# Experts: four pairs' results kept on chip and added by products with 0/1 matrices; the sum arrays read back in another order

### What does this kernel compute?

```python
CAP = 2 * (T * K // E)                      # 48 places per expert
topk_w, topk_ids = _grouped_topk(router_logits, bias)
...
buf = jnp.zeros((E, CAP + 1, H), x.dtype).at[se, slot].set(x[tok])[:, :CAP]
h = jax.nn.silu(jnp.einsum('ech,ehf->ecf', buf, w_gate)) * jnp.einsum('ech,ehf->ecf', buf, w_up)
out = jnp.einsum('ecf,efh->ech', h, w_down)
gathered = out[se, jnp.minimum(pos, CAP - 1)] * valid.astype(x.dtype)[:, None]
...
return jax.ops.segment_sum(gathered * w, tok, num_segments=Tn)
...
return (y + shared).reshape(orig_shape)
```

### What was edited?

The results of pairs 28 to 31 are copied into an SBUF tile and are not scattered. For each of the four pairs VectorE builds a 0/1 matrix of 112 rows by 2048 tokens, in four comparisons of 512 columns each, after the copies of pairs 20 to 27; it marks which token a row belongs to. TensorE multiplies these with the kept results (64 products of 256 columns, in f32) into the PSUM banks in which the identity products then add arrays 2 and 3. The reads of arrays 0 and 1 are issued as soon as the even scatters have landed and are interleaved with those of arrays 2 and 3; VectorE adds array 1 to array 0 a quarter at a time, just before its use. The filler products ahead of the sums (`keep_busy`) go from five to two.

```diff
@@ -1377,6 +1377,7 @@
     ROWS = N + P
     ARRAYS = 4
     NW, EARLY, LATE = 12, 5, 8
+    KEPT = 4
     GB = 4
     GROUPS = B // GB
     PARTS = 8
@@ -2016,7 +2017,10 @@
             psi = lambda name, shape: inner.enter_context(nc.psum_tensor(f"moe_{name}", shape, F32))
             NX, USED = 16, SLOTS + CAP
             rows_of = (slice(0, SLOTS), slice(SLOTS, USED))
-            gathered = sbi("gathered", [P, NX, W])
+            KEPT, SCATTERED = moe.KEPT, PAIRS - moe.KEPT
+            SHIFT = B * D - (NX - KEPT) * W
+            gathered_home = sbi("gathered_home", [P, SHIFT + NX * W])
+            gathered = gathered_home[:, SHIFT:].rearrange("p (q w) -> p q w", w=W)
             xgT = sbi("xgT", [P, 2, DH, USED])
             gate2, h2, hT2 = sbi("gate2", [P, 2, F]), sbi("h2", [P, 2, F]), sbi("hT2", [F, 2, USED])
             y2 = sbi("y2", [P, 4, D])
@@ -2028,9 +2032,15 @@
             scattered = [sem("scattered0"), sem("scattered1")]
             NG, QB = 8, B // 8
             by_seq = lambda ap: ap.rearrange("p (b d) -> p b d", b=B)
-            gathered_flat = gathered[:].rearrange("p q w -> p (q w)")
             w_flat = w_gu[:].rearrange("p n k c f -> p (n k c f)")
-            part = [keep["x_tok"], by_seq(keep["xT"][:].rearrange("p c t -> p (c t)")), by_seq(gathered_flat[:, 0:B * D]), by_seq(w_flat[:, 0:B * D])]
+            part = [keep["x_tok"], by_seq(keep["xT"][:].rearrange("p c t -> p (c t)")), by_seq(gathered_home[:, 0:B * D]), by_seq(w_flat[:, 0:B * D])]
+            merged_flat, places = latent.merged_home[:], latent.keys[:].rearrange("p b t -> p (b t)")
+            by_half = lambda lo, hi: (lo.rearrange("p b e -> p (b e)"), hi.rearrange("p b e -> p (b e)"))
+            halves_of = lambda whole: (whole[:, 0:N // 2], whole[:, N // 2:N])
+            place_of = [halves_of(merged_flat[:, 0:N]), halves_of(merged_flat[:, N:2 * N]), by_half(moe.order_key[:], moe.exp_logits), halves_of(places)]
+            kept_rows, places_loaded, kept_set, marked = sbi("kept_rows", [P, KEPT]), sem("places_loaded"), sem("kept_set"), sem("marked")
+            kept_y = moe.weights.rearrange("p b e -> p (b e)").rearrange("p (k d) -> p k d", d=D)
+            MARK_FROM, PIECES, PIECE = PAIRS - KEPT - 8, 4, N // 4
             sums_ps = [t[:, k, 0:2 * D].rearrange("p (b d) -> p b d", d=D) for t in (xgT_ps, gu_ps, hT_ps, y_ps) for k in range(2)]
             HALVES = 4
             quarter = lambda h: slice(h * B // HALVES, (h + 1) * B // HALVES)
@@ -2047,16 +2057,15 @@
                 for q in range(HOMES, PAIRS):
                     sp.wait_ge(y_ready, q - HOMES + 1)
                     load_experts(sp, q)
-                sp.wait_ge(scattered[0], 16 * PAIRS // 2)
-                for h in range(HALVES // 2):
-                    for k in range(2):
-                        sp.dma_start(part[k][:, quarter(h)], moe.array(k)[:, quarter(h)]).then_inc(first_loaded[h], 16)
-                sp.wait_ge(scattered[1], 16 * PAIRS // 2)
-                for g in range(NG // 2):
-                    sp.dma_start(part[2][:, group(g)], moe.array(2)[:, group(g)]).then_inc(parts_loaded[g], 16)
-                for h in range(HALVES // 2, HALVES):
-                    sp.dma_start(part[0][:, quarter(h)], moe.array(0)[:, quarter(h)]).then_inc(first_loaded[h], 16)
-                for g in range(NG // 2, NG):
+                sp.wait_ge(y_ready, PAIRS - HOMES + 5)
+                sp.dma_start(places, io["moe_places"].unsqueeze(0).to_broadcast([P, N])).then_inc(places_loaded, 16)
+                sp.wait_ge(scattered[0], 16 * SCATTERED // 2)
+                for g in range(NG):
+                    if g % 2 == 0:
+                        h = g // 2
+                        sp.dma_start(part[0][:, quarter(h)], moe.array(0)[:, quarter(h)]).then_inc(first_loaded[h], 16)
+                    if g == 0:
+                        sp.wait_ge(scattered[1], 16 * SCATTERED // 2)
                     sp.dma_start(part[2][:, group(g)], moe.array(2)[:, group(g)]).then_inc(parts_loaded[g], 16)
                 for g in range(NG):
                     sp.wait_ge(normed, g + 1)
@@ -2073,7 +2082,7 @@
                             pool.wait_ge(x_gathered[q % 8], 16 * (q // 8))
                         need(pool, h2_ready, q - NX + 1)
                         nc.gpsimd.indirect_dma_start(gathered[0:USED, q % NX, :], None, table, bass.IndirectOffsetOnAxis(ap=rows[0:USED, q:q + 1], axis=0)).then_inc(x_gathered[q % 8], 16)
-                    if q >= AHEAD:
+                    if AHEAD <= q < SCATTERED + AHEAD:
                         s = q - AHEAD
                         pool.wait_ge(y_copied, s + 1)
                         need(pool, scattered[s % 2], 16 * (s // 2))
@@ -2089,7 +2098,7 @@
                 def first_stage(q):
                     if q > 1:
                         pe.wait_ge(xT_copied, q - 1)
-                    keep_busy(nc, xgT_ps[:, q % 2, :], keep["ident"][:], keep["xT"][:, 0, 0:512], 1 if q else 2)
+                    keep_busy(nc, xgT_ps[:, q % 2, :], keep["ident"][:], moe.keys[:, 0:512], 1 if q else 2)
                     pe.wait_ge(x_gathered[q % 8], 16 * (q // 8 + 1))
                     for c in range(DH):
                         ins = nc.tensor.transpose(xgT_ps[:, q % 2, c * USED:(c + 1) * USED], gathered[0:USED, q % NX, c * P:(c + 1) * P], keep["ident"][0:USED, 0:USED])
@@ -2131,13 +2140,19 @@
                         down(q - 3)
 
                 pe.wait_ge(xT_copied, PAIRS)
-                keep_busy(nc, xgT_ps[:, 1, :], keep["ident"][0:F, :], w_dn[:, 0].rearrange("p k d -> p (k d)"), 5)
                 pe.wait_ge(hT_copied, PAIRS)
+                pe.wait_ge(marked, PIECES * KEPT)
+                pe.wait_ge(y_copied, PAIRS - 1)
+                keep_busy(nc, xgT_ps[:, 1, :], keep["ident"][:], moe.keys[:, 0:512], 2)
                 pe.wait_ge(y_copied, PAIRS)
                 for g in range(NG):
+                    for i in range(QB):
+                        for k in range(KEPT):
+                            nc.tensor.matmul(sums_ps[g][:, i, :], place_of[k][g // (NG // 2)][0:USED, bass.ts((g * QB + i) % (B // 2), T)], kept_y[0:USED, k, :],
+                                             start=(i == 0 and k == 0), stop=False)
                     pe.wait_ge(parts_loaded[g], 32)
                     for k in range(2, 4):
-                        ins = nc.tensor.matmul(sums_ps[g], keep["ident"][:], part[k][:, group(g)], start=(k == 2), stop=(k == 3))
+                        ins = nc.tensor.matmul(sums_ps[g], keep["ident"][:], part[k][:, group(g)], start=False, stop=(k == 3))
                     ins.then_inc(summed, 1)
 
             @block.scalar
@@ -2160,11 +2175,13 @@
                         if s > 1:
                             act.wait_ge(y_ready, s - 1)
                         nc.scalar.copy(hT2[:, s % 2], hT_ps[0:F, s % 2, 0:USED]).then_inc(hT_copied, 1)
-                act.wait_ge(scattered[1], 16 * PAIRS // 2)
+                act.wait_ge(scattered[0], 16 * SCATTERED // 2)
                 for g in range(NG):
-                    if g == NG // 2:
-                        for h in range(HALVES // 2, HALVES):
-                            nc.scalar.dma_start(part[1][:, quarter(h)], moe.array(1)[:, quarter(h)]).then_inc(first_loaded[h], 16)
+                    if g % 2 == 0:
+                        h = g // 2
+                        nc.scalar.dma_start(part[1][:, quarter(h)], moe.array(1)[:, quarter(h)]).then_inc(first_loaded[h], 16)
+                    if g == 0:
+                        act.wait_ge(scattered[1], 16 * SCATTERED // 2)
                     nc.scalar.dma_start(part[3][:, group(g)], moe.array(3)[:, group(g)]).then_inc(parts_loaded[g], 16)
                 for g in range(NG):
                     act.wait_ge(shift_ready, g + 1)
@@ -2174,6 +2191,14 @@
 
             @block.vector
             def _(dve):
+                def mark(n):
+                    k, piece = n // PIECES, n % PIECES
+                    if n == 0:
+                        dve.wait_ge(places_loaded, 16)
+                    nc.vector.tensor_scalar(place_of[k][piece // 2][0:USED, bass.ts(piece % 2, PIECE)], places[0:USED, bass.ts(piece, PIECE)], kept_rows[0:USED, k:k + 1], None, ALU.is_equal).then_inc(marked, 1)
+
+                nc.vector.tensor_copy(kept_rows[0:USED, :], rows[0:USED, SCATTERED:]).then_inc(kept_set, 1)
+                dve.wait_ge(kept_set, 1)
                 for q in range(PAIRS + 1):
                     if q < PAIRS:
                         dve.wait_ge(silu2_ready, q + 1)
@@ -2187,8 +2212,12 @@
                     if q >= 1:
                         s = q - 1
                         dve.wait_ge(y_ready, s + 1)
-                        need(dve, scattered[s % 2], 16 * (s // 2 - 1))
-                        nc.vector.tensor_copy(y2[0:USED, s % 4], y_ps[0:USED, s % 2, 0:D]).then_inc(y_copied, 1)
+                        if s < SCATTERED:
```

(16 more changed lines are left out.)

### What did one profiled run look like?

The page is one execution under the profiler, slowest core; times in us unless marked ns, Lnnn a source line. Parts: engine busy times, 40 slices in busy tenths (PEclk is TensorE's granted clock), DMA queues, the critical chain, the costliest instruction groups (busy, mean ns, idle before and its releaser), DMA issues. The chain is left out here.

```text
span 1165.1 us, 24242 instructions
## 1 busy us (share of the span) xinstructions
PE 1049.9 (90%) x8919; PEld 654.5 (56%) x8933; DVE 846.1 (73%) x2010; ACT 580.2 (50%) x1582; POOL 266.4 (23%) x331
## 2 busy tenths in 40 slices
PE   9799989999889999897999978899999998799955
PEld 5467657777433333354555557677777775344422
DVE  3699978999768878589984997854587877933326
ACT  2346444544257667554442336477777774322202
POOL 5201001121111112224422110410000001167842
PEclk9899999999899999999999999999999999999977
DMA  6833332000222221710000003940000001768566
GB/s 196 134 91 102 107 107 77 2 2 3 73 64 87 83 82 55 116 44 1 1 1 1 2 1 103 317 114 20 20 20 19 23 19 38 231 187 224 86 146 254
DMA packets 79200, 94.82 MB, mean 81 GB/s; under 512 B 17504, under 2 KB 61478, under 8 KB 78822
## 3 DMA queue, kind: packets, MB, share of 16 engines
q1 hardware_dynamic: 69644, 79.72, 23.8%
q0 software_dynamic: 6496, 9.57, 4.4%
q10 hardware_dynamic: 2944, 3.98, 1.0%
HBM read 68.65 MB, written 21.97 MB: 78 GB/s over the span
## 5 line engine op out<-in xcount | busy, mean ns | idle before, releaser
L533 DVE TENSOR_REDUCE gqa_x_slots<-banks 128x8 f32<-128x1024 f32 x64 | 78.4, 1226 | 29.1 <-PE banks L424 19.9
L490 ACT ACTIVATE gqa_expT<-banks 128x1024 f32<-128x1024 f32 x64 | 65.5, 1023 | 52.4 <-PE banks L445 52.4
L1755 ACT ACTIVATE mla_probs<-mla_scores,mla_neg_max 128x128 f32<-128x128 f32 x256 | 90.3, 385 | 0.1
L786 PE MATMUL banks<-ff_x_parts,ff_w_gate_up 128*128 128x512 bf16 x370 | 86.1, 379 | 2.4 <-PEq L63 1.7
L445 PE MATMUL banks<-gqa_x_slotsT,gqa_keys 32*128 32x512 f32 x256 | 74.0, 649 | 13.3 <-issue 5.4
L1828 DVE TENSOR_REDUCE mla_neg_max<-mla_scores 128x8 f32<-128x1024 f32 x32 | 39.2, 1225 | 62.9 <-PE mla_scores L1653 36.3
L424 PE MATMUL banks<-gqa_keys_bd,xT 32*128 32x512 f32 x256 | 73.6, 661 | 1.6 <-PEq L63 1.3
L1643 PE MATMUL mla_q_ps<-xT,mla_merged_home 128*128 128x128 f32 x512 | 62.4, 275 | 0.0
L1680 PE MATMUL mla_out_ps<-mla_merged_home,mla_attT 128*128 128x256 f32 x256 | 60.7, 380 | 0.7 <-ACT mla_attT L1769 0.7
L786 PEld LDWEIGHTS banks<-ff_x_parts,ff_w_gate_up 128*128 128x128 bf16 x384 | 37.4, 98 | 42.2 <-issue 2.3
L1643 PEld LDWEIGHTS mla_q_ps<-xT,mla_merged_home 128*128 128x128 f32 x512 | 59.7, 192 | 0.0
(11 more groups left out here) (452 smaller groups left out, 2575.8 us busy)
## 6 DMA issues: line engine op xcount, KB each, us to landing
gqa_keys_bd<-in_gqa_keys_bd SPq DMA_DIRECT2D x16, 512.0 KB, 3.4
moe_w_gu<-in_moe_w_gu SPq DMA_DIRECT2D x14, 384.0 KB, 5.5
moe_w_dn<-in_moe_w_down SPq DMA_DIRECT2D x24, 192.0 KB, 5.2
moe_sums<-moe_zeros SPq DMA_DIRECT2D x2, 2176.0 KB, 10.4
ba_attended<-in_moe_w_gu SPq DMA_DIRECT2D x10, 384.0 KB, 4.0
x_tok<-in_mla_kv_wo SPq DMA_DIRECT2D x8, 320.0 KB, 3.7
ttt_by_token<-ttt_g_pairs SPq DMA_DIRECT2D x4, 576.0 KB, 4.6
ttt_lanes<-ttt_by_token SPq DMA_DIRECT2D x16, 144.0 KB, 6.0
```

The costliest lines, as they stand in the source:

```text
L490: nc.scalar.activation(expT[:, k % 2, 2 * u:2 * u + 2, :], scoresT, ACT.Exp, scale=HD ** -0.5).then_inc(exp_ready, 1)
L533: nc.vector.tensor_reduce(x_slots[:, b % 2, :, c * NJ + 2 * half:c * NJ + 2 * half + 2, HD].rearrange("p g j -> p j g"), scores[:, of].rea ...
L786: ins = nc.tensor.matmul(tile[:, n % 2], w_up[:, c, k, f * P:(f + 1) * P], x_parts[:, g % 2, part, c, :], start=(c == 0 and part == 0), st ...
L1755: ins = nc.scalar.activation(probs[:, k % NB, e, i, :], scores[:, k % 2, e, i, :], ACT.Exp, bias=neg_max[:, k % 2, e, i:i + 1], accum_out= ...
```

### What were the times without the change?

| what | value |
|---|---|
| three runs | 1171.82, 1174.53, 1177.96 us (median 1174.53) |
| the profiled execution | 1166.95 us, span 1165.1 us |
| mean granted TensorE clock | 0.974 |
| TensorE busy | 1049.9 us (90%) |
| VectorE busy | 846.1 us (73%) |
| ScalarE busy | 580.2 us (50%) |
| GpSimd busy | 266.4 us (23%) |
| the 32 scatter-adds (L2080), GpSimd's issue of one | 1480 ns |
| VectorE copy of one pair's result (L2191) | 424 ns |

### Did it help?

New time over old: 1.0074, so slower.

The changed kernel takes 1181.97 us (median of 20 runs, 1177.72 to 1189.11), the kernel before 1172.82 us in 20 runs taken with them. The ratio is 1.0074, with a 95% interval of 1.0055 to 1.0092: slower by 0.74%, some 9 us. Two of the 20 runs of the kernel before (1188.38 and 1191.47 us) are slow ones, more than 1.5% above the fastest; without them its median is 1171.99 us. The profiled execution has a span of 1177.7 us.

A forecast was written before the change was run, and what follows sets the result against it. TensorE was to bound the end with 41 us of products at full clock, ending near 1163.8; 1163.8 + 8.2 = 1172.0 against 1165.1, +6.9 us. Forecast 1181.5 us, between 1175 and 1187 in 8 cases of 10.

The forecast's parts named there:

- Main cause: Behind the last pair, 64 f32 products (27 us) and sixteen identity products (14 us) make TensorE outlast reads and VectorE.
- The price of a product: In TensorE's added work, an instruction takes near 0.21 us, a product of two near 0.43 us; 64 take 27 us.
- TensorE's end: After the last pair's copy near 1119, TensorE's queue ends near 1163.8 us, some 39.6 us after about 1124.2.
- the clock: Behind the last pair, two filler products and the first group's start run at half speed, until about 1124.2 us.
- The comparisons cost nothing: The comparisons building the 0/1 matrices fall where VectorE waits for scatters and were given nothing.
- Start of the reads about 7 us earlier: With four scatter-adds out, the last lands near 1119, so the sum-array reads start about 7 us earlier.
- Reads and VectorE in 21 us after their start: Interleaved by group, the sum-array reads and VectorE need no more than about 21 us after their start.
- 1153 us as the end of a kernel in which reads and VectorE set it: If added products hide in waits for reads: end near 1153, time about 1162 us; faster by over 0.5% had 0.09.
- What the sum left out: The sum for the kernel's end: 1163.8 + 8.2 = 1172.0 us against 1165.1 before, +6.9 us.

### Why was the prediction right, and which of its steps were not?

The prediction was 1181.5 us, slower; measured were 1181.97 us. That the two agree to 0.5 us is partly luck. The forecast was +7 us on the median of three runs of the kernel before, 1174.53 us. Over 20 runs that median is 1172.82 us, 1.7 us lower, and the change cost 9.2 us, 2.2 us more.

**Main cause: right.** The 64 f32 products with 0/1 matrices that the change adds are the main cause of the loss. The prediction said that these products of 0.43 us and the sixteen identity products of 0.86 us, 41 us in one queue behind the last pair, would outlast the reads of the sum arrays and VectorE. In the changed kernel TensorE is the chain from 1131.56 to 1169.77 us, in turns of 3.46 and 1.72 us, and from 1150 us on the DMA engines are busy 0.16 of the time. With the products alone left out the kernel took 1162.73 us, 19 us less and 0.9907 of the kernel before; with half of them 1173.54 us, 0.9992. That is the cause shown, from both sides: the rest of the change earns 10 to 11 us and the products cost 19. The 10 us come with reads that are issued earlier relative to the last pair, by 8.7 us in the kernel without the products and 9.8 us in the changed one, as four scatter-adds fewer stand before them; the new order of the reads alone earned nothing (1174.64 us, 0.999). Fewer scatter-adds in the old order of reads were not run.

The Trainium skill, page "FP8 and Floating Point Precision", section "TensorE Precision Notes", says that true f32 takes four passes through the array. An estimate from that, with one column per tick at 2.4 GHz assumed, is 4 x 256 ticks or 0.427 us for a product; the trace agrees, as a product took 3.46 / 8 = 0.43 us.

**The price of a product: right, from a row that shows something else.** The prediction took 0.21 us per instruction from eight instructions in 1.60 us. These were weight loads of 128 columns, 0.20 us each. The products issued beside them started 0.216 us apart, and those of the changed kernel took 0.216 us each. Only because weight loads and products kept nearly the same pace did the figure come out.

**TensorE's end: right to half a microsecond, by two errors that cancel.** From the end of the last pair's copy to TensorE's last product the prediction had 1163.8 - 1119.4 = 44.4 us; it was 1169.8 - 1125.9 = 43.9 us. The step that failed is the clock: TensorE was to run at half speed for 4.8 us after the last copy, as the clock of 0.50 and 0.72 in the kernel before suggested, which costs 2.4 us. In the profiled execution the clock stayed at 1.00. The work was put too low instead: 2.4 + 39.6 = 42.0 us at full clock, where the trace has 1.5 us of filler products behind the copy, eight groups of 5.18 us, which are 41.4 us, and 0.7 us in which TensorE waited for the first group's arrays (until 1131.56). The clock of those first microseconds also matters less than its price: in the changed kernel without the 0/1 comparisons and their load it was 0.73 and 0.84 there, TensorE still waited for the reads, and the time from the last copy to the end was 53.0 us against 51.8.

**The comparisons cost nothing: right.** The prediction put the sixteen comparisons that build the 0/1 matrices at nothing, since VectorE waits where they stand. With them and their load of token numbers taken out of the changed kernel the ratio to the kernel before was 1.0076, with them 1.0074; added to the kernel before without the load they gave 0.9999. With the load as well the kernel before took 1181.69 us in four runs, 1.0111. That is left open.

**Start of the reads about 7 us earlier: too low.** It was 9.8 us relative to the last pair's copy. The scatter-add that the prediction called the last, issued at 1122.47 us, is the last of its parity only; one more follows at 1124.22.

**Reads and VectorE in 21 us after their start: wrong, and without effect on the time.** The DMA engines stayed full until about 1147 us, 24 us after the first read was issued (1122.66), and VectorE needs longer. Without the products it finished its last group 31.7 us after the first read (1126.55 to 1158.2), and 19.4 us of that were its own groups, one behind the other. With the new order of the reads alone it was 33.0 us, as before (32.9 us): the first group's data came 8.8 us after the first issue, its products ran at half clock for 3.9 us, and VectorE then needed 20.3 us. The prediction also named 1153 us as the end of a kernel in which reads and VectorE set it, and 1162 us as its time. That does not follow from the 21 us: 1119 + 21 + 8.2 is 1148. It came near, with 33.6 us behind the last copy against 35.4 measured without the products, and 1162.73 us.

**What the sum left out.** It gave +6.9 us for the time from the last pair's copy to the end, and the two profiles measured +6.1 us (45.7 and 51.8); the medians differ by 9.2 us. The +6 is steady: two other kernels without the products, the one before with the comparisons, with and without their load, have 46.2 and 45.8 us there, and the changed kernel without the comparisons has 53.0. The other 3 us lie before the last copy or in the scatter of single executions, and stay open. The profiles cannot place them, since the execution profiled before (1166.95 us) was faster than each of the 20 runs of its kernel. From the start of ScalarE's first copy of turned rows to the start of the last result copy it took 92.9 us, the changed kernel 97.0. In the changed kernel's first pairs TensorE was busy 2.84 and 2.58 of 4 us (1032 to 1040 us), and the clock was 0.72 and 0.86 behind that; in the execution before it was never idle there. But the kernel before with the comparisons added has the same idle times and 99.4 us for that stretch, at 0.9999 of the time of the kernel before, so they are hardly what the change costs; what makes them stays open.

### What carries over to other kernels?

Taking work off a slow chain of DMAs is worth what the next limit leaves of it: count what replaces it on the engine that must do it after the same last event, in order, per group. Here each group had 1.72 us of TensorE work and about 2.4 us of VectorE work (19.4 us for eight); 3.46 us of f32 products more put TensorE at 5.18 us and made it the limit, while half of them, at 3.45 us a group, only brought the kernel back to its old time. And a reordering of reads is worth nothing while the engine behind them is full from its first group to its last: with the new order VectorE's groups began 2.3 us earlier after the first read and took 2.3 us longer.

### What did the runs show of the hardware?

TensorE's granted clock behind the pairs differed between kernels and executions whose instructions before it are nearly alike: 1.00 in the changed kernel, 0.50 for 8 us (1130 to 1138) without the products, where TensorE had run two fillers and then waited, 0.50 and 0.80 with half of them, and 0.73 and 0.84 without the comparisons. TensorE was busy 2.59 of 4 us around the last copy in the first and 2.94 in the second. The 0.50 and 0.72 that the kernel before showed behind its last pair were no safe term of the sum for the changed one.

The windows of the kernel without the products (busy us of PE, PEld, DVE, ACT, POOL, then granted clock, DMA share, GB/s):

```profile
1126.00:1130.00 4.00, 2.94 (x12) 1.35 (x13) 1.61 (x5) 0.25 (x1) 0.25 (x1) 0.88 0.80 187
1130.00:1134.00 4.00, 1.47 (x2) 0.00 (x0) 1.23 (x1) 0.00 (x0) 0.00 (x0) 0.50 0.97 340
1134.00:1138.00 4.00, 3.03 (x4) 1.51 (x5) 0.00 (x0) 0.00 (x0) 0.00 (x0) 0.50 1.03 393
```

Single executions of this kernel vary by more than the effects of its smaller parts: four runs of the kernel before with the comparisons and their load went from 1174.98 to 1194.43 us, with a ratio of 1.0111, where two related kernels with 12 runs each showed no cost of the comparisons. The scatter goes with the granted clock: of the 20 runs of the changed kernel one with a mean clock of 0.981 took 1177.98 us and the one with 0.968 took 1189.11 us.
